# Channel attention: bf16 term stacks through DRAM replaced by 32-row fp32 tiles held on chip

**Profile.** One profiled execution on the slowest core, in us unless ns is written; L12 is line 12 of the kernel. 1 busy time (PEld: TensorE's weight loads), 2 busy tenths in 40 slices (PEclk: granted clock), 3 DMA queues, 4 the chain that ended last, 5 costly groups with the idle time before them and its releaser, 6 DMA issues.

```text
span 466.3 us, 18674 instructions; the slowest of 8 cores (454.5 to 466.3 us)
## 1 busy us (share of the span) xinstructions
PE 393.9 (84%) x8380; PEld 295.8 (63%) x8380; DVE 279.8 (60%) x998; ACT 149.7 (32%) x602; POOL 28.6 (6%) x42
## 2 busy tenths in 40 slices
PE   4044899968699999987899999999999999999996
PEld 2011444424377999877777777777777777777774
DVE  3554451574434333423068787887887887788776
ACT  1001323637622323241333333333333333323332
POOL 8300000000002001201000000000000000000000
PEclk9999999988999999999979999999999999999999
DMA  3322264999000000000000000000000000000000
GB/s 62 103 104 75 87 216 148 326 253 344 12 0 1 1 2 1 1 1 1 0 4 4 4 4 5 4 4 6 4 4 4 4 4 4 6 4 4 5 3 25
DMA packets 12901, 21.52 MB, mean 46 GB/s; under 512 B 3314, under 2 KB 10454, under 8 KB 12566
## 3 DMA queue, kind: packets, MB, share of 16 engines
q1 hardware_dynamic: 12512, 20.24, 14.2%
q10 hardware_dynamic: 310, 0.10, 0.1%
HBM read 18.84 MB, written 1.44 MB: 44 GB/s over the span
## 4 chain that ended last, share of the span: by engine, by line
DVE 25%; PE 22%; issue 3%; ACT 0%; DVEq 0%
PE ps L1752 15%; DVE work L1835 6%; DVE work L1830 6%; DVE work L1828 5%; PE ps L1747 5%; DVE work L1838 4%; DVE work L1833 4%; PE ps L1735 1%; ACT work L1796 0%; DVE ps L1811 0%; PE ps L1787 0%; DVE work L1843 0%; DVEq L1728 0%; DVE gi L1816 0%; DVE work L1805 0%
## 5 line engine op out<-in xcount | busy, mean ns | idle before, releaser
L1752 PE MATMUL ps<-w_hh,work 128*2 128x64 f32 x6144 | 112.1, 220 | 15.4 <-DVE work L1838 5.9
L1752 PEld LDWEIGHTS ps<-w_hh,work 128*2 128x2 f32 x6144 | 86.9, 85 | 42.9 <-DVE work L1838 38.9
L1747 PE MATMUL ps<-gi,ident 128*98 128x64 f32 (+1 forms) x768 | 104.6, 273 | 0.9 <-DVE gi L1816 0.9
L1747 PEld LDWEIGHTS ps<-gi,ident 128*98 128x98 f32 x768 | 77.1, 167 | 17.0 <-issue 3.2
L1794 ACT ACTIVATE work<-work 128x4 f32<-128x4 f32 x128 | 26.4, 207 | 139.2 <-DVE work L1828 139.2
L1828 DVE STREAM_TRANSPOSE work<-ps 128x64 f32<-128x64 f32 x128 | 32.2, 252 | 30.2 <-PE ps L1752 29.1
L1823 DVE STREAM_TRANSPOSE work<-ps 128x64 f32<-128x64 f32 x128 | 38.8, 303 | 5.2 <-PE ps L1747 4.5
L1835 DVE STREAM_TRANSPOSE work<-work 128x64 f32<-128x64 f32 x128 | 37.6, 294 | 1.6 <-ACT work L1796 1.2
L1830 DVE STREAM_TRANSPOSE work<-ps 128x64 f32<-128x64 f32 x128 | 38.1, 297 | 0.4 <-PE ps L1752 0.4
L904 DVE TENSOR_REDUCE cols<-ps 128x2 f32<-128x512 f32 x32 | 21.2, 688 | 27.2 <-PE ps L401 26.7
L401 PE MATMUL ps<-ring 75*128 75x256 bf16 x64 | 18.5, 413 | 18.6 <-DMA ring<-k_scratch 17.3
(11 more groups left out here) (184 smaller groups left out, 419.0 us busy)
## 6 DMA issues: line engine op xcount, KB each, us to landing
big<-in_L_cond_qkv_w SPq DMA_DIRECT2D x1, 6144.0 KB, 27.5
ring<-in_L_cond_out_w SPq DMA_DIRECT2D x1, 2048.0 KB, 14.3
ring<-in_L_cond_ffn_w SPq DMA_DIRECT2D x2, 1024.0 KB, 13.0
cond_w<-in_L_cond_ada_w SPq DMA_DIRECT2D x1, 1536.0 KB, 9.2
ring<-q_scratch SPq DMA_DIRECT2D x4, 288.0 KB
ring<-k_scratch SPq DMA_DIRECT2D x4, 288.0 KB
k_scratch<-work SPq DMA_DIRECT2D x4, 192.0 KB, 5.9
w_qkv<-in_L_cond_W_qkv SPq DMA_DIRECT2D x1, 768.0 KB, 7.1
```

What stands on the lines that cost most here:

```text
L1747: mm = nc.tensor.matmul(m.ps[0:REACH, g + t % 2, 0:gi[:, c, f].free_size()], m.ident[:, B * at:B * at + REACH], gi[:, c, f], start=True, s ...
L1752: return nc.tensor.matmul(m.ps[SLAB * j:SLAB * j + B, g + t % 2, 0:w.free_size()], state, w, tile_position=(0, SLAB * j), skip_group_check ...
```

**Old kernel.**

| quantity | value |
|---|---|
| time of the profiled execution | 467.99 us |
| its span on the slowest core (core 1) | 466.3 us |
| spans of the eight cores | 454.5 to 466.3 us |
| granted TensorE clock, mean of a core | 0.911 to 0.982 |
| busy: PE / VectorE / ScalarE | 393.9 / 279.8 / 149.7 us |
| first and last start of a matmul of the scores by query (L401) | 26.2 and 68.5 us |
| first and last start of a matmul of the scores by key (L427) | 44.5 and 84.5 us |
| first matmul of the third layer's projections (L1335) | 130.1 us |
| first step of the GRU (L1752) | 236.3 us |
| load of the 6 MB qkv weight (`big`), issue to landing | 27.5 us |

**Computes.**

```python
# x: (16, 128, 256), mask = cond_2048: (16, 256); C = 128 channels, T = 256, H = 16, Dh = 8
def _L0_cond_ref(x, mask, Wq, Wk, Wv, b):
    def proj(W):
        y = jnp.einsum('oc,bct->bto', W, x)
        return y.reshape(B, T, H, Dh).transpose(0, 2, 1, 3)
    Q, K, V = (proj(Wq), proj(Wk), proj(Wv))
    att = jnp.einsum('bhqd,bhkd->bhqk', Q, K) * (1.0 / math.sqrt(Dh)) + b[0]
    m = mask[:, None, None, :]
    att = att * m + (1.0 - m) * NEG_INF
    att = jax.nn.softmax(att, axis=-1)
    y = jnp.einsum('bhqk,bhkd->bhqd', att, V)
    return y.transpose(0, 2, 1, 3).reshape(B, T, C).transpose(0, 2, 1)

x = x + _L0_cond_ref(x, cond_2048, ...)   # channel attention (changed)
x = x + _L1_cond_ref(...)                 # token attention, 16 heads of 16, modulated RMS norm
x = x + _L2_cond_ref(...)                 # 16 heads of 128 (qkv_w: 256 x 6144), then an MLP
x = x + _L3_cond_ref(...)                 # GRU over 128 steps
```

**Patch.** Nothing of channel attention goes through DRAM any more. The two batch rows form one stream of 32 heads. The projection weights are spread by a padded layout, so that four groups of 32 partitions each hold two heads; a head is one of the two "variants" of its group, and a column of zeros and ones blanks the other variant's rows in the key operand. A head's scores are fp32 matmuls over 32 rows at `tile_position=(32 * j, 0)`, with j going round the four groups. Bias and maxima are rows of the same tile: the bias by an added product with `spread_rows`, the maxima by small matmuls that turn the columns of `nmax` into rows on top of a repeated projection of q, which ScalarE then copies to `q2`. Scores by key lag scores by query by 13 heads. Each of the two kinds of scores has a ring of three PSUM banks, and an exponential now covers one head. The new buffers lie in `big` and in the upper part of `work`; so `ring` is free from the start and all loads but one are issued at the start, while the 6 MB load into `big` waits until the last product with V.

```diff
-NPART = 3
 DH0 = N // H
-TERMS = NPART * NPART * DH0
-ROWS0 = TERMS + NPART
-PAIRS = H // 2
+SETS = 2
+PAIR = 2
+GROUPS = 4
+HEADS0 = B * H
+RING0 = 3
+LAG0 = 13
...
+            load_x(sp, a, m, 0)
             sp.dma_start(mask[:, 0], a["cond_2048"][0:1].broadcast_to([P, D])).then_inc(mask_loaded[0], 16)
-            sp.dma_start(xs[:, 1], a["x"][1]).then_inc(xs_loaded[1], 16)
+            sp.dma_start(rows[32:33].rearrange("p u t -> p (u t)"), a["cond_2048"].rearrange("b d -> (b d)").unsqueeze(0)).then_inc(b_loaded, 16)
+            sp.dma_start(b0[32:33, :], a["L0_cond_b"].unsqueeze(0)).then_inc(b_loaded, 16)
+            load_x(sp, a, m, 1)
             sp.dma_start(mask[:, 1], a["cond_2048"][1:2].broadcast_to([P, D])).then_inc(mask_loaded[1], 16)
-            sp.dma_start(w3[:, 2], a["WvT"]).then_inc(wv_loaded, 16)
-            rows_of = lambda t: t.rearrange("a d h t -> (a d) h t")
...
-            store_parts(0)
-            sp.wait_ge(ones_rows[0], 1)
...
             cond_load(sp, a, m)
             sp.dma_start(m.w_qkv1[:], a["L1_cond_W_qkv"].rearrange("(k p) n -> p k n", p=P)).then_inc(m.dma_w[0], 16)
-            sp.wait_ge(max_loaded[1], 32)
             load_l1(sp, a, m)
+            load_gru(sp, a, m)
+            load_ffn(sp, a, m)
+            sp.wait_ge(pv_s, 4 * B)
             load_l2(sp, a, m)
...
+            def project(b, s, q_bank, k_bank, k_at):
+                if b == 0 and s == 0:
+                    pe.wait_ge(padded, 1)
+                    pe.wait_ge(m.dma_x[0], 16)
+                nc.tensor.matmul(bank(q_bank, 0, D), wq[:, s], row(m.X, b), start=True, stop=True).then_inc(qk_proj, 1)
+                if s == 0:
+                    pe.wait_ge(xk_s, b + 1)
+                    pe.wait_ge(rows_s, b + 1)
+                    if b == 0:
+                        pe.wait_ge(spread_s, 1)
+                nc.tensor.matmul(bank(k_bank, k_at, k_at + D), wk[:, s], xk[:, b], start=True, stop=False)
+                nc.tensor.matmul(bank(k_bank, k_at, k_at + D), spread_rows[0:33], rows[0:33, b], start=False, stop=True).then_inc(qk_proj, 1)
+            def values(b, at):
+                if b == 0:
                     pe.wait_ge(wv_loaded, 16)
-                else:
-                    pe.wait_ge(mrow_s, 2 * c)
                 for k in range(2):
-                    mm = nc.tensor.matmul(m.ps[:, J_BANK, k * P:(k + 1) * P], xs[:, u, k * P:(k + 1) * P], w3[:, 2],
-                                          start=True, stop=True)
+                    mm = nc.tensor.matmul(bank(at, k * P, (k + 1) * P), row(m.X, b)[:, k * P:(k + 1) * P], w3[:, 2], start=True, stop=True)
                 mm.then_inc(v_proj, 1)
-            def scores_by_query(c, u, n):
-                if n % 8 == 0:
...
+            def scores_by_query(n):
+                b, s, v, j = where(n)
+                if j == 0:
+                    if v == 0:
+                        pe.wait_ge(q1_s, SETS * b + s + 1)
+                    if b == 0 and s == 0:
+                        pe.wait_ge(k_first, v + 1)
+                    else:
+                        pe.wait_ge(k_later, PAIR * (SETS * b + s - 1) + v + 1)
+                if n >= RING0:
+                    pe.wait_ge(nmax_s, n - RING0 + 1)
                 for q in range(2):
-                    mm = nc.tensor.matmul(m.ps[:, A_BANK + n % 2, q * D:(q + 1) * D], q_st[0:ROWS0, u, n, q * P:(q + 1) * P],
-                                          k_st[0:ROWS0, u, n], start=True, stop=True)
...
+                    mm = nc.tensor.matmul(bank(A_BANKS[n % RING0], q * D, (q + 1) * D), q1[group(j), b, s, q * P:(q + 1) * P],
+                                          kk[group(j), b, s, v], start=True, stop=True, tile_position=(32 * j, 0))
+                mm.then_inc(by_query[j], 1)
+            def turn_max(f):
+                b, s = divmod(f, SETS)
+                at = TURN_BANK(f)
+                pe.wait_ge(nmax_s, 8 * (f + 1))
+                nc.tensor.matmul(bank(at, 0, D), wq[:, s], row(m.X, b), start=True, stop=False, skip_group_check=True)
+                for q in range(2):
+                    for j in range(GROUPS):
+                        mm = nc.tensor.matmul(m.ps[32 * j:32 * j + PAIR, at, q * P:(q + 1) * P], nmax[:, f, j, q], m.ident[:],
+                                              start=False, stop=(q == 1), tile_position=(0, 32 * j), skip_group_check=True)
                 mm.then_inc(mturned, 1)
-            def scores_by_key(c, u, p):
-                if p % 4 == 0:
...
+            def scores_by_key(n):
+                b, s, v, j = where(n)
+                if v == 0 and j == 0:
+                    pe.wait_ge(q2_s, SETS * b + s + 1)
+                if n >= RING0:
+                    pe.wait_ge(exp_s, n - RING0 + 1)
+                for k in range(2):
+                    mm = nc.tensor.matmul(bank(S_BANKS[n % RING0], k * D, (k + 1) * D), kk[group(j), b, s, v, k * P:(k + 1) * P],
+                                          q2[group(j), b, s], start=True, stop=True, tile_position=(32 * j, 0))
+                mm.then_inc(by_key[j], 1)
+            def channel_pv(g):
+                b, a_, r = g // 4, g % 4 // 2, g % 2
+                if g % 4 == 0:
+                    pe.wait_ge(v_evac, b + 1)
+                    if b > 0:
+                        pe.wait_ge(yraw_s, b)
+                pe.wait_ge(exp_s, 4 * g + 4)
+                for k in range(2):
+                    for j in range(4):
+                        mm = nc.tensor.matmul(m.ps[group(j), Y_BANK, a_ * D:(a_ + 1) * D], vz[:, b, k, 4 * (g % 4) + j],
+                                              prob[:, (4 * g + j) % 8, k], start=(r == 0 and k == 0), stop=(r == 1 and k == 1),
+                                              tile_position=(0, 32 * j))
+                mm.then_inc(pv_s, 1)
             def select(c):
...
+            project(0, 0, S_BANKS[0], S_BANKS[1], 0)
+            project(0, 1, S_BANKS[2], S_BANKS[2], D)
+            values(0, Y_BANK)
+            pe.wait_ge(ident_s, 2)
+            for n in range(HEADS0 + LAG0 + 3):
+                if n < HEADS0:
+                    scores_by_query(n)
                 if n == 9:
-                    turn_max(0, 0)
-            scores_by_key(0, 0, 0)
...
+                    turn_max(0)
+                if n == 10:
+                    pe.wait_ge(q2_s, 1)
+                    project(1, 0, J_BANK, J_BANK, D)
+                if n == 12:
+                    pe.wait_ge(k_later, 4)
+                    values(1, J_BANK)
+                if n == 14:
+                    pe.wait_ge(v_evac, 2)
+                    project(1, 1, J_BANK, J_BANK, D)
+                if n == 17:
+                    pe.wait_ge(k_later, 6)
+                    turn_max(1)
+                if n == 25:
+                    turn_max(2)
+                if n == 33:
+                    turn_max(3)
+                if n == 35:
+                    pe.wait_ge(nmax_s, HEADS0)
+                    cond_products(nc, pe, m, A_BANKS[0], 0)
+                if n == 40:
+                    turn_x(0)
+                if LAG0 <= n < HEADS0 + LAG0:
+                    scores_by_key(n - LAG0)
+                if n - LAG0 >= 5 and (n - LAG0) % 4 == 1:
+                    channel_pv((n - LAG0 - 5) // 4)
+                if n == 32:
+                    select(0)
...
-            def channel_exps(c, p):
-                act.wait_ge(by_key, PAIRS * c + p + 1)
...
+            def copy_q1(b, s, at):
+                act.wait_ge(qk_proj, 2 * (SETS * b + s) + (1 if b == s == 0 else 2))
+                if b == 0 and s == 0:
+                    act.wait_ge(variant_s, 1)
+                nc.scalar.activation(q1[:, b, s], bank(at, 0, D), ACT.Identity, bias=bias_slot).then_inc(q1_s, 1)
+            def copy_k(b, s, at):
+                for v in range(PAIR):
+                    nc.scalar.activation(kk[:, b, s, v], bank(at, D, 2 * D), ACT.Copy, scale=variant[:, v:v + 1]).then_inc(k_later, 1)
+            def copy_values(b, at):
+                act.wait_ge(v_proj, b + 1)
+                if b == 0:
+                    act.wait_ge(blocks_s, 1)
+                dst = vz[:, b].rearrange("p k (g r j) c -> p (k g) r j c", r=2, j=4)
+                src = bank(at, 0, D).rearrange("p (a r j d) -> p a r j d", a=4, r=2, j=4)
+                for r in range(2):
+                    ins = nc.scalar.activation(dst[:, :, r, :, 16 * r:16 * r + 8], src[:, :, r], ACT.Copy)
+                ins.then_inc(v_evac, 1)
+            def copy_q2(f):
+                act.wait_ge(mturned, f + 1)
+                nc.scalar.activation(q2[:, f // SETS, f % SETS], bank(TURN_BANK(f), 0, D), ACT.Identity, bias=bias_slot).then_inc(q2_s, 1)
+            def channel_exps(n):
+                act.wait_ge(by_key[n % GROUPS], n // GROUPS + 1)
+                if n >= 8:
+                    act.wait_ge(pv_s, n // 4 - 1)
```

(167 more changed lines are left out.)

303 lines of the change are left out of this document (21 added, 282 removed).

**Predicted.** Channel attention's start was taken as bound by DMA and waiting, not arithmetic. Starting the stream 15 us sooner and 2 us from calmer DMA gave 467 - 15 - 2 = 450 us, between 433 and 467.

**Effect.** Change in run time: +0.91%.

The changed kernel takes 470.5 us (median of four runs, 470.06 to 472.22) against 466.2 us before (median of four, 464.51 to 496.64): ratio 1.0091, 95% interval 1.0056 to 1.0126. It is about 4 us slower, which is within 2%. Executions in which some cores were slowed whatever the kernel, such as the one of 496.64 us, are left out of the ratios and of the medians of the experiments.

The account below looks back on a forecast made before the run.

Parts of the forecast that it names:

- heads in different row groups overlap: Channel attention's scores: neighbouring heads overlap, so a head takes 1.3 to 1.5 us instead of 1.7 us in series.
- the late 6 MB load: Load behind channel attention: 27.5 us in the earlier table, expected to fit inside roughly 40 us of token attention.
- the denser stream reaches the higher clock: Channel attention on TensorE: fp32 halves would take 0.2 us at the higher clock, against 0.4 at the lower.
- The strongest way to the other side: Channel attention: no tile overlap, low clock, 2.7 us or more a head, stage end near 103, kernel 482 us; slower 0.11.
- first scores start: Start of channel attention: projection, padding, a copy and first scores need about 11 us, so the stream starts 15 us sooner.
- scores of 32 heads: Channel attention: the score matmuls of all 32 heads cost 45 us on TensorE.
- products with V: Channel attention: the products with V cost 7 us on TensorE.
- turning the maxima: Channel attention: turning the maxima costs 5 us.
- projections and all else inside the stream: Channel attention: projections and stalls cost 5 us.
- end of the stage: Channel attention ends near 73 us, against 88; near 60 us if the tiles overlap fully.
- from there to the third layer's first projection: Token attention behind channel attention: roughly 40 us, less 1 to 2 us from calmer DMA.
- calmer DMA behind the stage: Token attention stretch behind channel attention: calmer DMA saves 1 to 2 us more.

**Why the prediction was wrong.**

The prediction was 450 us, 433 to 467, most likely faster by over 2%; the change made the kernel about 4 us slower (470.5 us), which is within 2%. It had seen rightly that channel attention delays everything behind it, that the trips through DRAM were waiting time (17.3 and 6.6 us of TensorE's waits), that heads in different row groups overlap, that the late 6 MB load would not be waited for, and that the GRU gains nothing.

**The main cause.** The change put TensorE work in the place of waiting for DMA, and this work ran at the lower clock of 1.2 GHz for the greater part. Up to the end of the last product with V, TensorE was busy for 54.1 us and idle for 33.4 us before; with the change it is busy for 78.6 us and idle for 13.0 us. That is 24.5 us more work against 20.4 us less idle time. With the 13 heads that run alone computed over whole rows instead of 32-row tiles (only to measure, as this sums four groups in their scores), the same number of matmuls took the kernel to 460.7 us, 1.4% below the kernel before and 9.8 us below the change: the clock was then up before the two kinds of scores ran together, and the last products with V started at 72.3 to 76.6 us instead of 85.4 to 91.2. With the scores in bf16, otherwise the same, the kernel took 455.1 us. So having the clock up earlier is worth 9.8 of the 20.5 us between the forecast and the measured time, even with the overlap of 13 heads given up for it; what the stage would take at the higher clock with all its overlap was not measured.

**The step that failed: "the denser stream reaches the higher clock".** It was taken for granted from the density. TensorE was busy for 10.00 of 10 us from 40 to 50 us, and the halves of the scores still started 0.43 us apart. They went to 0.21 us only at about 54 us on the slowest core, and back near 78 us when scores by key ran alone (granted clock 0.50 from 80 to 90 us). With all score matmuls over 128 rows, the first ten heads took TensorE about as long (9.99 us against 10.57), yet a projection behind them took 0.59 us instead of 1.22, and the clock stayed up to 100 us; as nothing overlapped any more, the time was 477.7 us. So in this stretch the rows in use decided whether the clock rose. What makes it fall is less clear. Warmed up by 20 full-array matmuls before the first projection, core 0 ran its first three heads in 1.15 us and lost the clock in the next seven, which took 7.79 us as without them. The tiled scores by query had short waits there for VectorE to free a bank (0.76 us the longest), and on two other cores the clock fell even before the first score, after waits of 1.25 and 0.58 us between projections over whole rows. Two tiled streams side by side held the higher clock where they began with it (129 records from 40 to 50 us behind the 13 heads over whole rows), but they did not soon raise it: it took 16 us in the change, and 49 us on one core of the warmed kernel (34 to 83 us). The Trainium skill, page "TensorE: Matmul & The Clock Gate", section "What's actually happening", says that the default state is throttled and that activity releases it. The trace agrees that the stage starts at the lower level and leaves it only later, under work, but a busy TensorE was not enough: 54 records in 10 us at full busy share, against 109 in 9.63 us later.

**The strongest way to the other side** was put as tiles that do not overlap at a low clock, a head costing 2.7 us or more and the stage ending near 103 us. That figure does not follow from its own terms: 11 us to the first scores, 32 heads at 2.7 us and 17 us for products with V, turns and projections are 114 us. Half of this way came true, since the clock stayed low for much of the stream. The tiles did overlap (12 halves of three heads in 2.10 us, where 1.7 us is one head alone). The Trainium skill, page "TensorEngine Tiling (Array Packing)", section "Key Properties", says that different tiles can work in parallel, which these 2.10 us confirm. The measured time lies within 2% of the one before, and this and slower together had a chance of 0.28. That was too small, since nothing in the profile before showed a stretch of that stage above the lower clock until 80.7 us on the slowest core: the products with V had a median of 634 ns against 379 at the higher clock. The scores by key of one pair of heads took 1.03 us until then and 0.60 us from there on, core 1:

```profile
75.63 1.03 PE L427 MATMUL ps<-ring 78*128 78x256 bf16 x4
...
80.71 0.60 PE L427 MATMUL ps<-ring 78*128 78x256 bf16 x4
```

**The sum, term by term, on the slowest core** (the measured terms from start to next start in TensorE's timeline).

| term | predicted | measured |
|---|---|---|
| first scores start | 11 us | 17.3 us (14.9 on six cores) |
| scores of 32 heads | 45 us | 46.2 us, waits included |
| products with V | 7 us | 11.0 us |
| turning the maxima | 5 us | 6.5 us |
| projections and all else inside the stream | 5 us | 10.5 us |
| end of the stage | 73 us | 91.5 us |
| from there to the third layer's first projection | roughly 40 us, less 1 to 2 | 44.2 us (42.6 before) |
| GRU | unchanged | unchanged |

The term of the scores is right by luck. It priced a head at 1.3 to 1.5 us at the higher clock, with little overlap. At the higher clock both kinds of scores of four heads, 32 halves, took 2.98 us (62.98 to 65.96 us), 0.75 us a head; at the lower one those of three heads, 24 halves, took 3.88 us (43.47 to 47.35 us), 1.3 us a head. So the tiles overlapped nearly twice as well as forecast, the clock was at half of what was forecast for the greater part, and the two errors cancel. In the other terms nothing cancels. One group of products with V takes 1.9 us at the lower clock and 1.0 us at the higher one, a repeated projection with its turn 2.1 and 1.1 us, and the projections and values of the second batch row, which ran wholly at the lower clock, take 7.5 us; selection, a turn and the products of the embedding, 3.0 us, had no term of their own.

The start was too early by 6.3 us because the projection was priced without looking at what it is made of. TensorE waits until 9.4 us for its padded weights, and then the projections and values ahead of the first head take 7.9 us at the lower clock, one after another (9.39 to 17.28 us). With the loads of the later layers held back, the first scores started at 14.9 to 15.6 us on all cores, so contention has only about 2.5 us in it, on two cores. The expected gain from calmer DMA behind the stage did not come: that stretch took 44.2 us instead of 42.6. TensorE waits for no DMA in it. It begins at the lower clock, where four halves of the first projection of token attention take 3.76 us instead of 1.88. The third layer then gave 1.4 us back, so that the GRU starts 4.2 us later.

**Why the slowest core matters so much.** In the kernel before, cores of one execution already ended between 454.5 and 466.3 us. The three that ended first (cores 0, 2 and 7) are those whose clock came up by 60 us and then stayed up for the greater part: core 0 had its last products with V at 77.7 us, core 1, which was at the lower clock to 80 us, at 87.1. The change starts earlier but brings all cores close to each other (463.7 to 470.5 us), none of them early.

**What to carry to other kernels.**

Before trading DMA time for TensorE work, find out from the length of one known matmul which clock the stage runs at, and price the new work at that clock; a busy TensorE is no proof of the higher one. Row tiles of 32 overlap well, yet the single tiled stream at the start did not raise the clock here, nor hold it when it was up. A stage may gain from running its first, unpaired stretch over whole rows, even with the overlap lost. For a kernel that is to be used, the other groups' rows would have to be blanked for that, and no run here measured its price. With many cores the time follows the core whose clock comes up last: look at all of them, not at one.

**What the runs showed of the hardware beyond that.**

The column of the granted clock reads 1.00 in stretches at the lower clock as long as the record holds no change: from 20 to 50 us of the changed kernel it reads 1.00 with halves 0.43 us apart, and with 20 matmuls ahead of it, which raised the clock first, a stretch with the same spacing reads 0.50. The mean granted clock of a core inherits this. Before the change the slowest core, at the lower clock to 80 us, reads 0.981, and the one that ended first reads 0.940. The length of one known matmul (0.6 or 1.2 us for a 256-column fp32 projection) was the better witness. And the return of the clock is not the same on all cores: in one execution with those 20 matmuls one core came back at 36 us and another only at about 83 us. They ended 19.5 us apart (458.3 and 477.8 us), of which 2.1 us were there already when their first scores started (12.1 and 14.2 us).
